# Cross-attention and expert layer on eight cores: the last stage changed in four places, and 13 of 48 score steps lowered by VectorE

### What is the reference?

```python
# attention: 16 query heads of 128, 4 key heads, 1024 + 512 keys, 512 wide
q = rope(rms_norm(layernorm(x) @ Wq.T)); k = rope(rms_norm(kv_in @ Wk.T)); v = kv_in @ Wv.T
probs = softmax(q @ k.T * SCALE)
x = x + (probs @ v) @ Wo.T
# layer of 8 experts, the best 2 for each row, and a shared one
y = layernorm(x)
scores = sigmoid(y @ gate_w.T); sel = top_k(scores + expert_bias, 2)
routed = swiglu_bf16(y * scores[sel], w1, w2, w3)        # hidden width 352
shared = silu(y @ sw1.T) * (y @ sw3.T) @ sw2.T
out = x + shared + routed
```

### What was edited?

In the loop 13 steps (`VEC_STEPS`) have no `shift` matmul. Once in a group a matmul spreads the group's maxima to all partitions (`spread_maxima`), ScalarE copies the result to SBUF (`lowered_by`), and VectorE adds that to the scores in their bank before ScalarE reads them. In the last stage: the last head of the third group is projected inside the loop, as the others are; 11 idle matmuls stand ahead of the transposes and not 16; `diag_low` is made half by ScalarE and half by GpSimd, and three and not two chunks of the second shared product stand ahead of the matmuls that use it; the shared expert's down product goes, in two halves, into the banks of the last expert, so that `ps_y` is complete after the seventh expert.

```diff
-KEEP_WARM = 16
+KEEP_WARM = 11
+VEC_SHIFT = ((6, 7, 11), (5, 7, 11), (5, 7, 11), (3, 5, 7, 9))
+VEC_STEPS = tuple(g * KT + kt for g in range(KVH) for kt in VEC_SHIFT[g])
+MAX_SPREAD = 10
...
+        lowered_by = [oraw] + [kv_plain[:, 0, g % 2 * 512:(g % 2 + 1) * 512] for g in range(1, KVH)]
... TensorE, scores(s) and shift(s)
-                    pe.matmul(ps_s[s % RING], kh[:, g, keys], q[:, g, 1], start=False, stop=False)
+                    mm = pe.matmul(ps_s[s % RING], kh[:, g, keys], q[:, g, 1], start=False, stop=s in VEC_STEPS)
+                    if s in VEC_STEPS:
+                        mm.then_inc(s_mm, 1)
...
+                    if s in VEC_STEPS:
+                        return
...
+                def spread_maxima(g):
+                    pe.wait_ge(diagm_done, g + 1)
...
+                    pe.matmul(ps_gr, minus[:, :], diagm[:, g % 2], start=True, stop=True).then_inc(max_spread, 1)
... sums(g)
+                    if g < KVH - 1:
+                        pe.wait_ge(max_copied, g + 2)
... the loop
+                    if s == 1:
+                        spread_maxima(0)
+                    elif kt == MAX_SPREAD and g + 1 < KVH:
+                        spread_maxima(g + 1)
...
-                        elif OUT_AT <= kt < OUT_AT + REP - (g == KVH - 1):
+                        elif OUT_AT <= kt < OUT_AT + REP:
                             project_out(g - 1, kt - OUT_AT)
                 last_sums()
-                project_out(KVH - 2, REP - 1)
                 project_out_last()
... shared_down
-                    for f in range(NF):
-                        cols = slice(f * P, (f + 1) * P)
-                        pe.matmul(ps_y, hs_split[:, 0, cols], sw2_high[f], start=False, stop=False)
-                        pe.matmul(ps_y, hs_split[:, 0, cols], sw2_low[:, f], start=False, stop=False)
-                        mm = pe.matmul(ps_y, hs_split[:, 1, cols], sw2_high[f], start=False, stop=(f == NF - 1))
-                    mm.then_inc(down_mm, 1)
+                    for half, ps in zip(HALVES, ps_last):
+                        for f in range(NF):
+                            cols = slice(f * P, (f + 1) * P)
+                            pe.matmul(ps[:, 0:D // 2], hs_split[:, 0, cols], sw2_high[f][:, half], start=(f == 0), stop=False)
+                            pe.matmul(ps[:, 0:D // 2], hs_split[:, 0, cols], sw2_low[:, f, half], start=False, stop=False)
+                            pe.matmul(ps[:, 0:D // 2], hs_split[:, 1, cols], sw2_high[f][:, half], start=False, stop=False)
...
-                shared_up(1, range(DC // 2))
+                shared_up(1, range(DC - 1))
...
-                    pe.wait_ge(diag_low_done, 4 * (j + 1))
+                    if j:
+                        pe.wait_ge(diag_low_rest, 1)
+                    else:
+                        pe.wait_ge(diag_low_done, E // 2)
...
-                shared_up(1, range(DC // 2, DC))
+                shared_up(1, range(DC - 1, DC))
... ScalarE, the loop
+                    if s in VEC_STEPS:
+                        act.wait_ge(lowered, VEC_STEPS.index(s) + 1)
+                    else:
+                        act.wait_ge(s_mm, s + 1)
...
+                    if s == 2 or (kt == KT - 1 and g + 1 < KVH):
+                        spread = 0 if s == 2 else g + 1
+                        act.wait_ge(max_spread, spread + 1)
+                        if spread == 1:
+                            act.wait_ge(s_mm, KT)
+                        copy(lowered_by[spread], ps_gr).then_inc(max_copied, 1)
...
-                for e in range(E):
+                for e in range(E // 2):
                     act.activation(diag_low[:, e], idt[:, :], ACT.Copy, scale=weight_low[:, e:e + 1]).then_inc(diag_low_done, 1)
... GpSimd, after the loop
+                pool.wait_ge(weight_split, 2)
+                diagonal(pool, diag_low[:, E // 2:E], weight_low[:, E // 2:E], E // 2).then_inc(diag_low_rest, 1)
... VectorE, the loop
-                    if g and OUT_AT < kt <= OUT_AT + REP - (g == KVH - 1):
+                    if g and OUT_AT < kt <= OUT_AT + REP:
                         add_head(g - 1, kt - OUT_AT - 1)
+                    if s + 2 in VEC_STEPS:
+                        dve.wait_ge(s_mm, s + 3)
+                        dve.wait_ge(max_copied, (s + 2) // KT + 1)
+                        dve.tensor_tensor(ps_s[(s + 2) % RING], ps_s[(s + 2) % RING], lowered_by[(s + 2) // KT], ALU.add)\
+                            .then_inc(lowered, 1)
... after the loop and at the end
-                        add_head(g - 1, REP - 1)
...
-                dve.wait_ge(down_mm, E)
+                dve.wait_ge(down_mm, E - 1)
                 dve.tensor_tensor(xres[:, :], xres[:, :], ps_y, ALU.add).then_inc(y_added, 1)
                 dve.wait_ge(y_added, 1)
                 for j, cols in enumerate(HALVES):
-                    dve.wait_ge(down_mm, E + j + 1)
+                    dve.wait_ge(down_mm, E + j)
```

More of the change, by code:

```diff
@@ L80 @@
 OUT_AT = 3
+VEC_SHIFT = ((6, 7, 11), (5, 7, 11), (5, 7, 11), (3, 5, 7, 9))
+VEC_STEPS = tuple(g * KT + kt for g in range(KVH) for kt in VEC_SHIFT[g])
+MAX_SPREAD = 10
+assert min(VEC_SHIFT[0]) >= 5 and all(min(v) >= 2 for v in VEC_SHIFT)
 HALVES = tuple(slice(j * D // 2, (j + 1) * D // 2) for j in range(2))
@@ L323, in build @@
         part_sums = sem("part_sums")
+        max_spread, max_copied, lowered = sem("max_spread"), sem("max_copied"), sem("lowered")
         sw_high_done, sw_low_done = sem("sw_high_done"), sem("sw_low_done")
@@ L333, in build @@
         weight_split, diag_high_done, diag_low_done = sem("weight_split"), sem("diag_high_done"), sem("diag_low_done")
+        diag_low_rest = sem("diag_low_rest")
         xe_done, up_mm, silu_done, h_done, down_mm, y_added = (
@@ L551, in scores @@
                     pe.matmul(ps_s[s % RING], kl[:, g, keys], q[:, g, 0], start=False, stop=False)
-                    pe.matmul(ps_s[s % RING], kh[:, g, keys], q[:, g, 1], start=False, stop=False)
+                    mm = pe.matmul(ps_s[s % RING], kh[:, g, keys], q[:, g, 1], start=False, stop=s in VEC_STEPS)
+                    if s in VEC_STEPS:
+                        mm.then_inc(s_mm, 1)
                 def shift(s):
                     g = s // KT
+                    if s in VEC_STEPS:
+                        return
                     pe.wait_ge(diagm_done, g + 1)
                     pe.matmul(ps_s[s % RING], minus[:, :], diagm[:, g % 2], start=False, stop=True).then_inc(s_mm, 1)
+                def spread_maxima(g):
+                    pe.wait_ge(diagm_done, g + 1)
+                    if g == 0:
+                        pe.wait_ge(v_low, KT)
+                    elif g == 1:
+                        pe.wait_ge(max_copied, 1)
+                    else:
+                        pe.wait_ge(x_added, REP * (g - 1))
+                    pe.matmul(ps_gr, minus[:, :], diagm[:, g % 2], start=True, stop=True).then_inc(max_spread, 1)
                 def values(s):
@@ L741, in down @@
                             mm = pe.matmul(ps[:, 0:cols.stop - cols.start], hidden[:, f * P:(f + 1) * P],
-                                           weights[:, f, cols], start=(f == 0 and (r == 1 or last)),
-                                           stop=(f == NF - 1 and last))
+                                           weights[:, f, cols], start=(f == 0 and r == 1),
+                                           stop=(f == NF - 1 and r >= E - 1))
                         mm.then_inc(down_mm, 1)
@@ L898, in _ @@
                     g, kt = divmod(s, KT)
-                    act.wait_ge(s_mm, s + 1)
+                    if s in VEC_STEPS:
+                        act.wait_ge(lowered, VEC_STEPS.index(s) + 1)
+                    else:
+                        act.wait_ge(s_mm, s + 1)
                     if s >= RING:
```

### What does the profiler show before the change?

One profiled execution on the slowest core, in us unless ns is written; L12 is line 12 of the kernel. 1 busy time (PEld: TensorE's weight loads), 2 busy tenths in 40 slices (PEclk: granted clock), 3 DMA queues, 4 the chain that ended last, 5 costly groups with the idle time before them and its releaser, 6 DMA issues.

```text
span 257.8 us, 3896 instructions; the slowest of 8 cores (250.6 to 257.8 us)
## 1 busy us (share of the span) xinstructions
PE 240.6 (93%) x1240; PEld 190.9 (74%) x1240; DVE 177.7 (69%) x285; ACT 144.8 (56%) x407; POOL 151.3 (59%) x161
## 2 busy tenths in 40 slices
PE   6399989986998999998999999999999999999995
PEld 4178878864886888886888877887687678587883
DVE  1489879756639795688777677997698672655743
ACT  4358756575474868637556553864468554345220
POOL 1068999956969799615876745577557956020000
PEclk9779999999799999999999999999999999999999
DMA  6899436055000000005999700409998999400001
GB/s 155 173 323 260 113 87 160 0 85 161 1 0 0 3 0 0 4 0 169 187 216 235 255 0 1 165 0 153 172 152 239 139 156 170 89 0 3 0 3 41
DMA packets 8451, 26.22 MB, mean 102 GB/s; under 512 B 1392, under 2 KB 2032, under 8 KB 6768
## 3 DMA queue, kind: packets, MB, share of 16 engines
q1 hardware_dynamic: 7280, 16.54, 22.8%
q0 software_dynamic: 1152, 9.44, 22.4%
HBM read 35.15 MB, written 0.26 MB: 137 GB/s over the span
## 4 chain that ended last, share of the span: by engine, by line
PE 70%; POOL 11%; DMA 7%; DVE 4%; ACT 3%; issue 3%; SPq 1%; DVEq 0%; POOLq 0%; ACTq 0%
PE banks L462 5%; PE banks L468 5%; PE banks L471 5%; PE banks L575 4%; PE banks L701 4%; PE banks L530 4%; PE banks L551 4%; PE banks L552 4%; PE banks L550 4%; PE banks L604 4%; PE banks L573 4%; PE banks L572 4%; PE banks L558 4%; DMA kv_plain<-in_wk 3%; DMA work_plain<-in_x 3%
## 5 line engine op out<-in xcount | busy, mean ns | idle before, releaser
L1056 POOL TENSOR_TENSOR work<-work_plain,work 128x512 fp32r<-128x512 f32 x48 | 63.1, 1321 | 33.2 <-ACT work L907 27.7
L904 ACT ACTIVATE work_plain<-banks 128x512 f32<-128x512 f32 x48 | 28.9, 602 | 36.1 <-PE banks L558 33.6
L1184 DVE TENSOR_REDUCE mx<-banks 128x1 f32<-128x512 f32 (+1 forms) x48 | 31.7, 686 | 17.4 <-PE banks L530 17.4
L462 PE MATMUL banks<-work 128*128 128x512 f32 x108 | 31.2, 411 | 1.2 <-ACT work L779 1.2
L468 PE MATMUL banks<-work 128*128 128x512 f32 x108 | 29.6, 395 | 0.0
L471 PE MATMUL banks<-work 128*128 128x512 f32 x108 | 29.2, 390 | 0.0
L907 ACT ACTIVATE work<-banks 128x512 fp32r<-128x512 f32 x48 | 28.7, 598 | 0.0
L999 POOL TENSOR_TENSOR work_plain<-work_plain 128x512 f32<-128x512 f32 x16 | 24.2, 1516 | 3.3 <-ACT work_plain L840 1.5
L1254 DVE TENSOR_TENSOR banks<-banks,work_plain 128x512 f32<-128x512 f32 x35 | 24.1, 688 | 0.8 <-ACT work_plain L904 0.6
L462 PEld LDWEIGHTS banks<-work 128*128 128x128 f32 x108 | 20.6, 198 | 5.1 <-issue 1.4
L468 PEld LDWEIGHTS banks<-work 128*128 128x128 f32 x108 | 20.7, 192 | 4.7
(11 more groups left out here) (157 smaller groups left out, 526.0 us busy)
## 6 DMA issues: line engine op xcount, KB each, us to landing
kv<-in_wexp POOLq DMA_DIRECT2D x6, 1152.0 KB, 18.2
kv_plain<-in_wq SPq DMA_DIRECT2D x4, 1024.0 KB, 8.3
work_plain<-in_wo SPq DMA_DIRECT2D x4, 1024.0 KB, 9.7
work<-in_wexp POOLq DMA_DIRECT2D x2, 1152.0 KB, 23.5
q_plain<-in_ctxt SPq DMA_DIRECT2D x8, 256.0 KB, 3.7
work_plain<-in_sw SPq DMA_DIRECT2D x1, 1536.0 KB, 28.4
kv_plain<-in_wk SPq DMA_DIRECT2D x4, 256.0 KB, 5.3
kv_plain<-in_wv SPq DMA_DIRECT2D x4, 256.0 KB, 8.4
```

The lines of the kernel that those rows point to most:

```text
L462: pe.matmul(ps, high[:, c], weights[:, 0, c], start=(c == 0), stop=False)
L904: act.activation(p[:, s % RING], ps_s[s % RING], ACT.Exp, scale=SCALE).then_inc(p_done, 1)
L1056: pool.tensor_tensor(pl[:, s % RING], p[:, s % RING], ph[:, s % RING].bitcast(F32), ALU.subtract)\
L1184: dve.tensor_reduce(mx[:, g % 2, heads[0]:heads[1], c:c + 1].rearrange("p h a -> p (h a)"), ps_m[max_bank(j)][:, 0:count * n].rearrange("p ...
```

### How long did it take before?

| | before |
|---|---|
| median of 3 runs (lowest to highest) | 259.19 us (257.19 to 259.39) |
| the profiled execution: its own time, its span | 259.56 us, 257.8 us |
| spans of the 8 cores | 250.6 to 257.8 us |
| busy share PE / DVE / ACT / POOL | 93 / 69 / 56 / 59 % |
| chain that ended last: PE / POOL / DMA / DVE / ACT | 70 / 11 / 7 / 4 / 3 % |

### What was predicted before the run?

The prediction took TensorE's matmuls to bound the kernel in the loop, and after it the chain that ended last. Its terms, 1.1 + 0.5 + 1.1 + 0.9 + 0.5 = 4.1 us, gave 255.1 us, range 252.6 to 257.6 us.

### Did it help?

Faster: a run takes 1.0% less time than it did.

| | before | after |
|---|---|---|
| median of 11 runs (lowest to highest) | 258.97 us (257.01 to 261.62) | 256.20 us (254.28 to 256.83) |
| ratio, 95% interval | | 0.9896 (0.9861 to 0.9931) |
| the profiled execution: span, spans of the 8 cores | 257.8 us, 250.6 to 257.8 us | 254.5 us, 247.9 to 254.5 us |

The kernel is 1.04% faster by the ratio, with an interval from 0.7 to 1.4%, and 2.8 us by the medians; 255.1 us were forecast, within 252.6 to 257.6 us. Some executions ran in a slower state, seen in the granted clock of one die; the medians count them, the ratios leave them out.

The account below looks back on a forecast made before the run.

Parts of the forecast that it names:

- The loop: Four groups of matmuls: 9 x 0.234 = 2.1 us less on TensorE, about 1 us given back in waits, so 1.1 us gained.
- The charge: Third group's last head, moved from after the loop into it: 0.87 us come back as matmuls in the loop.
- The 1 us: Last four steps of second and third group, and ScalarE's copy at group borders: TensorE waits giving back about 1 us.
- the lowering's worth: In the loop: 13 matmuls removed and 4 added per the change, less waits of TensorE, gives 1.1 us.
- VectorE's busy share: Third group: VectorE busy 24.53 us of 29; 13 adds of 0.69 us bring it to some 92% of a shorter group.
- The strongest case for slower: Loop: VectorE paces, each lowered step holds up ScalarE, then TensorE by 0.69 us, 9 us in all; 263 us; slower 0.06.
- The stretch up to the transposes: After the loop: moved head and wait behind it leave the chain, 1.4 us; fewer idle matmuls, about 1.1 us.
- The weights of the experts: After the loop: ScalarE's eight pieces become four beside GpSimd, 2.46 us shrink, chunk moved ahead fills the wait; about 0.9 us.
- The end: Last add of 0.70 us goes behind the shared product, less a little for matmuls of half width: 0.5 us.

### Why was the prediction right in its direction, and where its sum was wrong?

The main cause of the gain is the last stage, not the loop. The kernel went from 258.97 to 256.20 us (ratio 0.9896); by stages of the trace the loop took 1.4 us more and what follows it 3.7 us less. With the changes of the last stage alone, and all steps lowered by TensorE as before, it took 254.47 us against 257.46 us on the same chip, ratio 0.9889, so they carry the whole gain. With the lowering by VectorE alone the ratio was 1.0055 (1.0006 to 1.0103), a small loss. That the time still fell within the forecast range is owed to its width, 2.5 us to either side: the loop alone missed its forecast by 1.6 us.

Point by point, by stages of the trace:

- **The loop was to become 0.2 us shorter; it became 1.42 us longer. This is the step that failed.** The forecast took 9 matmuls off TensorE (2.1 us), gave 1 us back for waits, and charged 0.87 us for the projection that moved into the loop. The charge was right: with the projection moved and no lowering the loop grew by 0.86 us. The 1 us was right in size and place, in the second and third group: they lose two and three matmuls, net of the one that spreads the maxima, 1.17 us, and become only 0.12 and 0.05 us shorter. Its reason was another. The forecast named a packed VectorE and ScalarE's copy; the records show TensorE waiting for GpSimd, whose operations at the borders of the groups took 1.81 and 1.66 us, and not 1.29, beside subtracts of VectorE. What was left out was the last group, for which the forecast had no wait. A weight subtract of VectorE met three GpSimd operations in a row there and took 4.54 us (at most 1.43 us before), and a reciprocal and a lowered step stood behind it: TensorE was held for 1.3 us by its records, ScalarE for 3.6 us. With that one subtract put two steps later the last group fell from 21.20 to 19.47 us, and with GpSimd's loads put five steps later to 18.94 us. In the first of these the loop is 1.17 us shorter than without the lowering, where 1.1 us had been forecast: the lowering's worth was right, and the one collision, 1.73 us, ate it all and more. By stages that kernel takes 136.87 us from the start of the loop to the end against 140.86 before, 4.0 us less, where 4.1 were forecast; its whole time, 254.81 us against 257.46 before on the same chip, is too uncertain to show it.
- **VectorE's busy share was the wrong thing to look at.** The forecast argued from 24.5 busy us of 29 that VectorE could take the adds. It did: they take 0.69 us each, as forecast. The limit came from when VectorE's operations with two inputs in SBUF fall beside GpSimd's. Such subtracts took 0.54 us alone, up to 1.6 us against one GpSimd operation and 4.54 us against three; adds with an operand in PSUM took 0.67 to 0.70 us throughout. That much the Trainium skill has in "SBUF — State Buffer", section "Who interferes with whom": a VectorE instruction with two inputs in SBUF contends with a GpSimd instruction that reads SBUF, and one with at most one such input, outside VectorE's two-port modes, doesn't. The trace agrees with both halves, by the times just given.
- **The strongest case for slower** was that each of the 13 lowered steps holds up ScalarE and TensorE by its 0.69 us, 263 us in all. It didn't come: with the one subtract out of the way TensorE's waits in the loop are for GpSimd's and ScalarE's parts of a step, and none is for a lowered one.
- **The stretch up to the transposes** was to shrink by 1.4 us (the moved projection, counted before its cost in the loop) and 1.1 us (5 fewer idle matmuls), 2.5 us; it shrank by 2.77 us. By the starts of TensorE's records the moved projection and the wait behind it gave 1.54 us, the fewer idle matmuls 1.16 us (3.68 to 2.52 us in the chain) and the last projections 0.08 us. The granted clock stayed at full speed.
- **The weights of the experts**, 0.9 us forecast, gave 0.70 us. ScalarE's 2.46 us did go, but VectorE's two diagonals, 1.28 us for the pair before, took 2.13 us beside the diagonal that GpSimd now makes, and TensorE waited for the second of them. It fits the same contention, since each of the three reads two operands in SBUF; that is not shown, since no run took GpSimd's diagonal away alone.
- **The end**, 0.5 us forecast, gave 0.30 us less 0.06 us for a shared product in twice as many matmuls of half the width (18 at 0.12 us in place of 9 at 0.233 us).

Sum by stages: +1.42 - 2.77 - 0.70 + 0.06 - 0.30 = -2.3 us, against a forecast of -4.1 us; the medians differ by 2.8 us with an interval of about 0.9 us to either side. The four changes of the last stage were run together only; what each gave is read from the stages and the chain.

### What carries over to other kernels?

When work moves to an engine with time to spare, look in each stretch at what slows it down from beside and at what stands in its queue, not at its busy share: one operation that has to wait for a neighbour holds up everything queued behind it. Place VectorE's operations with two inputs in SBUF where GpSimd has gaps, above all not where GpSimd has just issued loads and is behind. When a change has parts, and the start of the slowest core varies by more than the effect, compare stages from the same landmarks on every core: here the stages of the loop repeat to 0.06 us on all cores where whole times are uncertain by 1 us.

### What did the runs show of the hardware?

- One VectorE subtract came through only after three GpSimd operations in a row, 3.78 us, and not after the first. By the records it even started 0.35 us before the first of them. The Trainium skill, "SBUF — State Buffer", section "SBUF: two separate sides", says that whichever starts first gets the shared ports for the whole instruction; by the recorded starts that is not what happened here, though times on GpSimd are rough. In the kernel before another subtract, begun at 201.19 us while GpSimd ran four operations in a row, was through in 0.97 us. GpSimd was held up too: operations of 1.29 us took 1.81 and 1.66 us where a subtract had begun just ahead of them. Why one subtract gets in between two GpSimd operations and the other doesn't stays open; it is not chance, since each of the two repeats on all 8 cores.
- In the profiled executions of the two kernels the cores reached the loop between 109.4 and 116.9 us, with the same code ahead of it, and from there on the cores of one execution agreed to 0.08 us in every stage. There the first stage alone decides which core is the slowest; why its length varies stays open.
